# Two late loads moved from ScalarE's DMA queue to SyncE's, behind the stores of units 4 and 5

## What was changed

The table that says behind which unit a late load is issued now names units 4 and 5, and the issue stands in SP's program, not ScalarE's. SP, having issued the store of unit 4, waits for the store of unit 1 to land and issues the load of unit 19; having issued the store of unit 5, it waits for the store of unit 2 and issues the load of unit 20. All later stores are issued after that.

```diff
-REFILL_BEHIND = {16: 19, 17: 20}
+REFILL_BEHIND = {4: 19, 5: 20}
...
             for u in STORED:
                 sp.wait_ge(gelu_ready, gelus_through(u))
                 sp.dma_start(out_dram(u), result(u, 0, width(u))).then_inc(stored[u], DMA)
+                if u in REFILL_BEHIND:
+                    late = REFILL_BEHIND[u]
+                    sp.wait_ge(stored[REFILL[late]], DMA)
+                    sp.dma_start(cells(late, 0, WIDE), in_dram(late)).then_inc(loaded[late], DMA)
             for u in STORED:
                 sp.wait_ge(stored[u], DMA)
...
                     nc.scalar.activation(result(u, first, PIECE), source, GELU).then_inc(gelu_ready, 1)
-                if u in REFILL_BEHIND:
-                    late = REFILL_BEHIND[u]
-                    act.wait_ge(stored[REFILL[late]], DMA)
-                    act.dma_start(cells(late, 0, WIDE), in_dram(late)).then_inc(loaded[late], DMA)
```

## The computation

```python
# x: (8, 512, 128, 128) float32, wc: (4, 128, 128) float32
xr = transpose(x, (0, 2, 3, 1)).reshape(B, H, W, 4, 128)
out = einsum('bhwij,ijk->bhwik', xr, wc)          # four groups of 128 channels
out = out.reshape(B, H, W, C).transpose(0, 3, 1, 2)
return gelu(x + out, approximate=False)
```

## Baseline

| what | value |
|---|---|
| time, median of 3 runs | 204.87 us (204.34 to 205.16) |
| the profiled execution's own time | 204.97 us |
| its span, slowest core | 203.4 us |
| spans of the even cores 0, 2, 4, 6 | 203.0, 203.4, 202.4, 201.7 us |
| spans of the odd cores 1, 3, 5, 7 | 199.6, 200.1, 199.7, 200.2 us |
| TensorE busy | 130.8 us (64% of the span) |
| VectorE busy | 88.6 us (44%) |
| ScalarE busy | 68.5 us (34%) |
| DMA moved | 67.24 MB, mean 331 GB/s |

### Profiler output for the unedited kernel

How to read it: one execution, slowest core, us unless ns; L and a number is a source line. 1 busy time by engine, 2 the same in 40 slices (tenths; PEclk the granted TensorE clock), 3 DMA queues, 4 the chain that set the end, 5 groups by cost and what they waited for, 6 DMA issues and landing times.

```text
span 203.4 us, 1188 instructions; the slowest of 8 cores (199.6 to 203.4 us)
## 1 busy us (share of the span) xinstructions
PE 130.8 (64%) x256; PEld 40.4 (20%) x256; DVE 88.6 (44%) x128; ACT 68.5 (34%) x65; POOL 0.2 (0%) x4
## 2 busy tenths in 40 slices
PE   0679999999999999999999999529950000000000
PEld 0222222222222222222222222113310000000000
DVE  0126666666767676767676767404650000000000
ACT  0040345454545454545455555642450000000000
POOL 0000000000000000000000000000000000000000
PEclk9999999999999999999999999976997555555555
DMA  5999999999999999999999999999999999999992
GB/s 131 277 324 324 341 331 331 338 345 346 351 326 367 321 352 336 346 336 394 382 349 356 348 237 249 370 338 384 375 358 348 346 352 353 350 350 360 350 365 87
DMA packets 6342, 67.24 MB, mean 331 GB/s; under 512 B 704, under 2 KB 704, under 8 KB 960
## 3 DMA queue, kind: packets, MB, share of 16 engines
q1 hardware_dynamic: 6048, 64.03, 92.5%
q10 hardware_dynamic: 288, 3.15, 4.7%
HBM read 33.62 MB, written 33.55 MB: 330 GB/s over the span
## 4 chain that ended last, share of the span: by engine, by line
PE 57%; DMA 14%; issue 3%; DVE 1%; ACT 1%; SPq 0%; DVEq 0%; ACTq 0%
PE products L138 53%; DMA places<-x 14%; PE parked L138 4%; DVE places L149 1%; ACT places L162 1%; SPq L119 0%; DVEq L147 0%; ACTq L160 0%
## 5 line engine op out<-in xcount | busy, mean ns | idle before, releaser
L138 PE MATMUL products<-places,weights_head 128*128 128x512 f32 x240 | 119.9, 623 | 11.1 <-DMA places<-x 6.2
L149 DVE TENSOR_TENSOR places<-products,places 128x512 f32<-128x512 f32 x120 | 83.0, 692 | 47.8 <-PE products L138 47.8
L162 ACT ACTIVATE places<-places 128x1024 f32<-128x1024 f32 x60 | 63.4, 1057 | 72.4 <-DVE places L149 72.4
L138 PEld LDWEIGHTS products<-places,weights_head 128*128 128x128 f32 x240 | 36.8, 192 | 94.1 <-issue 94.1
L138 PE MATMUL parked<-places,weights_head 128*128 128x512 f32 x12 | 7.3, 740 | 1.7 <-DMA places<-x 1.5
L138 PE MATMUL products<-weights_head 128*128 128x512 f32 x4 | 3.8, 1094 | 6.8 <-DMA weights_head<-wc_head 6.8
L149 DVE TENSOR_TENSOR parked<-parked,places 128x512 f32<-128x512 f32 x6 | 4.2, 700 | 4.8 <-PE parked L138 4.8
L149 DVE TENSOR_TENSOR weights_head<-products,weights_head 128x512 f32<-128x512 f32 x2 | 1.4, 691 | 10.0 <-PE products L138 10.0
L162 ACT ACT_TABLE_LOAD x1 | 1.3, 1283 | 11.5 <-DVE weights_head L149 11.5
L138 PEld LDWEIGHTS parked<-places,weights_head 128*128 128x128 f32 x12 | 2.4, 233 | 7.3 <-issue 7.2
L162 ACT ACTIVATE places<-parked 128x1024 f32<-128x1024 f32 x3 | 2.8, 1015 | 0.0
## 6 DMA issues: line engine op xcount, KB each, us to landing
out<-places SPq DMA_DIRECT2D x21, 1536.0 KB, 51.3
places<-x SPq DMA_DIRECT2D x19, 1536.0 KB, 47.1
places<-x ACTq DMA_DIRECT2D x2, 1536.0 KB, 18.0
weights_head<-wc_head SPq DMA_DIRECT2D x1, 576.0 KB, 5.6
out<-weights_head SPq DMA_DIRECT2D x1, 512.0 KB, 45.7
```

What stands on the lines that cost most here:

```text
L138: nc.tensor.matmul(product(u, n, first), weights, cells(u, first, BANK), start=True, stop=True).then_inc(product_ready, 1)
L149: nc.vector.tensor_tensor(total, product(u, n, first), cells(u, first, BANK), ADD).then_inc(sum_ready, 1)
L162: nc.scalar.activation(result(u, first, PIECE), source, GELU).then_inc(gelu_ready, 1)
```

## A guess before measuring

The prediction took the DMA to bound the kernel, with no bytes moved by the change. Most of 1.8 us from a better rate was expected back: 204.9 - 1.5 = 203.4 us, between 201.4 and 205.6.

## Measured

The kernel needs nearly the same time, 0.35% more.

| | time |
|---|---|
| before, median of 21 runs | 204.65 us (204.27 to 205.67) |
| changed, median of 21 runs | 205.51 us (204.99 to 206.41) |
| changed over before | 1.0035, 95% interval 1.0021 to 1.0048 |

The change made the kernel slower by 0.35%, about 0.7 to 0.9 us. This is small, but its interval lies clear of 1. In the profiled execution the eight cores took 203.5, 201.6, 203.6, 200.5, 202.9, 201.0, 201.6 and 203.5 us, a mean of 202.3; before, the mean of the spans in the table was 201.3.

The account below looks back on a forecast made before the run.

Parts of the forecast that it names:

- the sign: Whole kernel: faster by over 0.5% given chance 0.53, within 0.5% 0.33, slower 0.14.
- The step that failed: Core 2, both queues carrying data: 10.6 MB in 32 us would need 30.2 at 351 GB/s; 1.8 us go, 1.5 counted.
- The support that misled: Inside one queue, where loads give way to stores: rate 367 GB/s, claimed to show no loss.
- The DMA bounds the kernel: Whole kernel: DMA share 1.00 or more in every window from 20 to 190 us; stores drain at the end.
- TensorE's earlier end: TensorE should end near 140 us, 12 us earlier; ending its 17.20 us wait for unit 19 is worth nothing by itself.
- SP waited to 101 us: SP, after issuing the store of unit 4, should wait to about 104 us for the store of unit 1.
- The queue did not empty: At SP's wait, stores 2, 3, head and 4 should still be queued, together 15 us; the backlog then grows again.
- The rival: Engines over 15 us apart, some dry at about 104 us: 2 us lost, 207 us; no own chance, slower 0.14.

## Looking back

### Why the prediction was wrong

The prediction was 203.4 us, faster by 0.7%; the kernel became slower, 205.51 us against 204.65 (ratio 1.0035, interval 1.0021 to 1.0048). That 205.51 lies just inside the range of 201.4 to 205.6 is owed to the width of the range: the sign was wrong, and so was the reason given for it.

**The main cause.** The two late loads stand among the stores in one queue. That alone costs 0.35 to 0.40%, at each of the three places that were tried. With the loads in SP's queue behind the stores of units 10 and 11, where SP hardly pauses, the kernel took 1.0040 of the time before (1.0018 to 1.0062). With both loads in SP's queue behind the store of unit 4 it took 1.0036 (1.0010 to 1.0061). With the loads left in ScalarE's queue but issued at 102 and 109 us, as early as in the change, it took 1.0006 (0.9984 to 1.0027). With the loads left in ScalarE's queue where they were, and only the change's 31 us pause of SP added, it took 1.0004 (0.9982 to 1.0026).

How the time is lost is argued from the landings, not isolated. Each transfer has 16 landings in the trace, read as one for each DMA engine, and a store is complete with the last of them. They drift apart while the loads pass. From first to last landing it is 6.3 to 8.0 us after the loads in the three kernels with one queue (the changed one, and those with the loads behind units 10 and 11 or both behind unit 4), and 3.7 to 5.0 in the three with two (before, the pause alone, the loads early). At the last store the slowest is 2.7 us behind the mean against 1.9. That is 0.8 us, about what was measured (0.7 to 0.9), but it is a mean over eight cores of single executions; core 2 alone has 3.2 us before and 2.3 changed. With two queues an engine can pass loads and stores in turn. The Trainium skill says so under "DMA: Bandwidth & Descriptors", section "Queues, rings and completion order": an engine alternates between the queues that have work, a packet at a time. The traces agree as far as they go: before the change, the late load of unit 19 landed on core 2 between 134.5 and 135.7 us, in the midst of the 16 landings of the store of unit 7 (130.1 to 139.6 us), which had been issued at 86.5 us, 32 us ahead of the load. And when loads and stores were cut small and issued in turns in one queue, the spread fell to 5.0 and 5.2 us, against 10.2 and 9.4 for the same pieces in runs, that is all pieces of the load and then all of the store. Those two kernels in turns still took 1.0028 (1.0003 to 1.0053) and 1.0025 (1.0005 to 1.0044) of the time before, so the spread may not be the whole of the cost.

**The step that failed.** It was this: while both queues carry data, core 2 moves 331 GB/s over 32 us, stores alone move 351, so the second queue costs 1.8 us and one queue gives most of it back. The low stretch was real, its owner was wrong. In the one-queue kernel it came back at once: 197 GB/s from 110 to 115 us, at a DMA share of 1.02, where there had been 347. With the loads in SP's queue behind units 10 and 11 it stood near 140 us (slices of 282 and 200 GB/s), and with the loads in ScalarE's queue but issued from 101.8 us on, at 102 to 107 us (a slice of 225). So it goes with loads that start among stores, in one queue or two, and one queue could not win it back. From 105 to 150 us core 2 moved a mean of 335 GB/s before and 330 after, and the eight cores 340 and 338. I had taken a difference between two stretches for the price of the one thing I had in mind that differed, the second queue. They differed in the kind of work as well.

**The support that misled.** "Where loads give way to stores inside one queue, the rate is 367 and shows no loss" (from 90 to 110 us of the kernel before) looked at the opposite passage, from loads to stores. It had no stretch in which loads follow stores in one queue, and that is the passage that the change makes. It is also the passage with the dip.

**What held.** The DMA bounds the kernel: its share was 1.00 or more in every window shown to 195 us, and TensorE's earlier end was worth nothing. It came at 141 us (140 forecast), 9.5 us earlier and not 12, as TensorE had ended at 150.4 us and not at 152. SP waited to 101 us (104 forecast). Unit 19 landed at 123.8 us and unit 20 at 133.2 (123 and 132 forecast). The queue did not empty.

**The rival.** It was named as: engines apart by more than the 15 us left in the queue run dry at 104 us, 207 us. No loss from running dry shows: the pause alone costs nothing, and the changed kernel's DMA share stayed at 0.96 or more in every stretch of 5 us from 100 to 195 us. Yet its subject, engines that are apart, is where the loss seems to lie: not as a hole at 104 us but as a wider spread behind the loads (7.6 us against 4.4) and at the last store (the slowest 2.6 us behind the mean against 2.1, changed and before).

### What to carry to other kernels

When the DMA is busy all the time, the kernel ends with the last landing of the last store, so look at how far apart the landings of one transfer are, over all cores and not on one, and not only at the mean share. Here two late loads among many stores were better left in a second queue than set in line with the stores, by 0.35 to 0.40%; where a kernel has such loads, it is worth trying. And before a low rate is put down to a part of the design, find a stretch that has the same mix of work without that part; if there is none, the price is a guess.

### What the runs showed of the hardware that was not expected

**A second issuing queue matters, a little, for the same bytes.** The Trainium skill, "DMA: Bandwidth & Descriptors", section "Rules for kernel authors", says that spreading transfers over the issuing engines does not help bandwidth, since all run on the same 16 DMA engines. Here the measurement differs in a small way: with 3.15 MB of 67.24 in the second queue, the kernel is 0.35 to 0.40% faster than with all in one.

**Small transfers in runs are dear, in turns far less so.** With four transfers of 1,536 KB cut into quarters, the kernel took 3.5% longer with loads and stores in runs and 0.28% longer in turns; cut into eighths of 16 rows, 2.0% and 0.25%. In the quarters in runs the DMA share from 110 to 131 us is 1.01 and the rate 256 GB/s, so the engines are slow and not idle. Why the cut costs so much in runs, no run here shows.

**Where late loads start behind stores, the rate falls for some 5 to 10 us**, from about 350 GB/s to about 200 to 270 in stretches of 5 us, in every kernel that was run with late loads in whole transfers: near 120 us before and with the pause alone, 110 us changed, 112 us with both loads together, 140 us with the loads later in SP's queue, 105 us with the loads early in ScalarE's. What in the chip does this no run here shows.
